# Moving the first distance table ahead of three weight-piece loads in ScalarE's program

### Which function is being tuned?

```
# x: 2 x 1024 tokens of 256 values; 8 experts, each token goes to its top 2
U      = (cond @ W_dec + b_dec)                      # per sample, rank 30
c      = x @ (U V)[:-1] + (U V)[-1]                  # conditioned tokens
logits = c @ gate_w.T
idx    = top_k(logits + lb_bias, 2)
w      = sigmoid(logits[idx]);  w = w / (sum(w) + 1e-6)
moe    = sum_e  we * (square(relu(c @ w1[e].T)) @ w2[e].T)
shared = square(relu(c @ cfc.T)) @ cproj.T
out    = x + moe + shared
```

### Which lines change?

ScalarE waited for the leading piece in DRAM (`vw_written[0]`), issued the three loads of it, and then computed the two distance tables. Now it computes the first distance table, then waits for the piece and issues the three loads, and then computes the second table. Nothing else differs.

```diff
             copy(wp[:, 1, :], vw_rest, ACT.Copy).then_inc(vw_mid, 1)
-            act.wait_ge(vw_written[0], 16 * VWR)
-            for n in range(3):
-                act.dma_start(wa[n * LANE:(n + 1) * LANE, :, :].rearrange("k (g r) h -> k g (r h)", r=VWR),
-                              vw_dram[0].rearrange("g k x -> k g x")).then_inc(w_hi_loaded, 16)
             act.wait_ge(iota_ready, 1)
             act.wait_ge(sum_ready, 1)
             for n, j in enumerate(both_j):
                 copy(away[n], iota[:, :], ACT.Abs, bias=neg_sum[:, j:j + 1], scale=2.0).then_inc(away_ready, 1)
+                if n == 0:
+                    act.wait_ge(vw_written[0], 16 * VWR)
+                    for l in range(3):
+                        act.dma_start(wa[l * LANE:(l + 1) * LANE, :, :].rearrange("k (g r) h -> k g (r h)", r=VWR),
+                                      vw_dram[0].rearrange("g k x -> k g x")).then_inc(w_hi_loaded, 16)
```

### Where does the old version spend its time?

The page is one execution under the profiler, slowest core; times in us unless marked ns, Lnnn a source line. Parts: engine busy times, 40 slices in busy tenths (PEclk is TensorE's granted clock), DMA queues, the critical chain, the costliest instruction groups (busy, mean ns, idle before and its releaser), DMA issues.

```text
span 133.2 us, 2570 instructions
## 1 busy us (share of the span) xinstructions
PE 109.5 (82%) x830; PEld 80.6 (60%) x830; DVE 62.5 (47%) x132; ACT 47.5 (36%) x81; POOL 61.8 (46%) x66
## 2 busy tenths in 40 slices
PE   0597788788549999999999999999999999997000
PEld 0133357353115476688888888888888888885000
DVE  2400125989272455584324232324327650899951
ACT  4000014141587436655545555555045553000000
POOL 8300000247777877874000587100177787757830
PEclk9999999999975569999999999999999999999965
DMA  2999999489698102769979998733228898857661
GB/s 69 364 411 414 409 408 417 186 300 350 206 275 341 41 30 98 187 182 175 346 193 291 337 377 279 228 105 134 79 82 253 246 276 243 265 158 219 189 193 57
DMA packets 25020, 31.33 MB, mean 235 GB/s; under 512 B 7664, under 2 KB 20336, under 8 KB 25008
## 3 DMA queue, kind: packets, MB, share of 16 engines
q1 hardware_dynamic: 14528, 16.55, 37.7%
q0 software_dynamic: 2816, 7.28, 18.8%
q10 hardware_dynamic: 7664, 7.34, 16.4%
HBM read 18.45 MB, written 11.47 MB: 225 GB/s over the span
## 4 chain that ended last, share of the span: by engine, by line
PE 57%; DMA 18%; SPq 5%; DVE 5%; POOL 5%; issue 3%; ACT 2%; ACTq 1%; POOLq 1%; DVEq 0%
PE y_ps L622 36%; DMA x_cols<-xT_dram 9%; PE z_ps L606 6%; PE z_ps L609 5%; POOL fin L406 5%; DMA vw_pieces<-vw_pieces_sb 3%; DMA expert_rows<-y_sb 3%; SPq L300 3%; PE sh_ps L507 3%; DMA fin<-expert_rows,slot_i 3%; PE z_ps L570 2%; ACT relus L693 1%; PE route_ps L521 1%; PE sh_ps L521 1%; DVE y_sb L823 1%
## 5 line engine op out<-in xcount | busy, mean ns | idle before, releaser
L622 PE MATMUL y_ps<-wdec_region,squares 128*128 x212 | 52.4, 392 | 0.0
L406 POOL DMA_INDIRECT fin<-expert_rows,slot_i x32 | 31.3, 978 | 34.9 <-DMA expert_rows<-y_sb 26.0
L622 PEld LDWEIGHTS y_ps<-wdec_region,squares 128*128 128x128 f32 x212 | 39.2, 195 | 4.7 <-issue 0.2
L876 DVE SCALAR_TENSOR_TENSOR squares<-z_ps,relus 128x512 f32<-128x512 f32 (+1 forms) x27 | 18.3, 679 | 30.3 <-ACT relus L706 30.3
L395 POOL DMA_INDIRECT t_sorted<-t_pieces,slot_i x24 | 23.7, 989 | 9.4 <-issue 7.0
L713 ACT ACTIVATE y_sb<-y_ps 128x512 f32<-128x512 f32 (+1 forms) x27 | 15.9, 589 | 17.5 <-PE y_ps L622 16.6
L706 ACT ACTIVATE relus<-z_ps 128x512 f32<-128x512 f32 (+1 forms) x27 | 15.9, 590 | 15.9 <-ACT y_sb L713 10.9
L606 PE MATMUL z_ps<-xt,w_major 128*128 128x128 bf16 x106 | 16.4, 228 | 0.2 <-ACT xt L698 0.2
L609 PE MATMUL z_ps<-xt,w_minor 96*128 96x128 bf16 x106 | 16.5, 228 | 0.0
L434 PE MATMUL sh_ps<-wdec_region,mu_sb 128*32 128x257 f32 x120 | 9.3, 437 | 6.2 <-DVE mu_sb L752 4.7
L606 PEld LDWEIGHTS z_ps<-xt,w_major 128*128 x106 | 10.5, 100 | 4.9 <-issue 4.0
(11 more groups left out here) (102 smaller groups left out, 97.6 us busy)
## 6 DMA issues: line engine op xcount, KB each, us to landing
expert_rows<-y_sb ACTq DMA_DIRECT2D x25, 256.0 KB, 3.4
wdec_region<-wdec_dram SPq DMA_DIRECT2D x7, 514.0 KB, 6.8
x_cols<-xT_dram SPq DMA_DIRECT2D x4, 512.0 KB, 11.2
w_sb<-w_dram SPq DMA_DIRECT2D x4, 512.0 KB, 13.6
w_sb<-xrows_dram SPq DMA_DIRECT2D x8, 256.0 KB
out_dram<-fin SPq DMA_DIRECT2D x16, 128.0 KB, 2.5
wdec_region<-w_dram POOLq DMA_DIRECT2D x2, 512.0 KB, 5.6
wdec_region<-w_dram SPq DMA_DIRECT2D x2, 512.0 KB, 6.2
```

The source lines that it names most:

```text
L406: nc.gpsimd.indirect_dma_start(out=fin[:, j, c, :], out_offset=None, in_=y_dram[g], in_offset=bass.IndirectOffsetOnAxis(ap=slot_i[:, c, j: ...
L622: last = mm(y_ps[:, n % 2, t * D:(t + 1) * D], squares[:, n % HRING, t, k * P:(k + 1) * P], w2_in[:, bass.ds(e, 1), k * D:(k + 1) * D].rea ...
L876: stt(squares[:, n % HRING, 0:count, :], z_ps[:, at_:at_ + count, 0:KD * P], 0.0, relus[:, n % 2, 0:count, :], ALU.max, ALU.mult).then_inc ...
```

### How fast was the old version?

| | before |
|---|---|
| median of three runs | 135.14 us (134.32 to 135.45) |
| the profiled execution's own time | 134.97 us |
| its span in the trace | 133.2 us |
| TensorE busy (matmuls) | 109.5 us, 82% |
| VectorE busy | 62.5 us, 47% |
| ScalarE busy | 47.5 us, 36% |
| GpSimd busy | 61.8 us, 46% |
| chain that ended last | PE 57%, DMA 18%, SPq 5%, DVE 5%, POOL 5% |

### Faster or slower?

The kernel now needs 1.3% less time.

| | before | after |
|---|---|---|
| median of 20 runs | 135.06 us | 134.72 us |
| lowest to highest | 134.18 to 137.28 us | 132.18 to 138.13 us |
| ratio of the undisturbed runs | | 0.987, 95% interval 0.9826 to 0.9914 |
| span of the profiled execution | 133.2 us | 131.8 us |

The ratio leaves out runs more than 1.5% above the fastest of their kernel, which for the change keeps 5 of 20 times, so the interval is narrower than the times are; the medians of all runs lie 0.34 us apart. Measured once more on another chip, the same change had a median of 135.12 us (10 runs) against 135.18 us (31 runs), a ratio of 1.0037 with the interval 0.9975 to 1.01. The second measurement does not repeat the 1.3% of the first, so no gain is shown. The forecast was 131.2 us.

A forecast was written before the change was run, and what follows sets the result against it. The prediction took the kernel between 31 and 40 us to be bound by the last two sorting tables. It summed 135.1 - 1.8 (tables) - 2.2 (clock) = about 131.2 us, with a range of 130.0 to 133.8 us.

The forecast's parts named there:

- The step on the table: ScalarE's wait, 31.1 to 33.0 us: first distance table fits in, second begins at 34.88 instead of 36.69 us, 1.81 us off.
- the clock stays at 1.00: TensorE around 36 to 39 us: idle cut to about 1.5 us, so full clock is kept, 2 to 3 us more.
- only the first term is left: 133.3 us: Fallback if TensorE's clock still falls: just the 1.8 us from the earlier distance tables is won.
- The stated way to no gain: Clock falls later, half speed covers second-layer matmuls, 1.8 us given back: 135.2 us; within 1% had chance 0.12.
- What is won early should reach the end: From 50 to 111 us TensorE has no gap and the final gather follows it, so early gains should last.
- the sum of the two terms: Whole kernel: 1.8 us from the tables and 2.2 us from the clock, off 135.1 us, giving about 131.2 us.
- the clock's term: Sixth set some 0.8 us shorter, more off first tile pairs until second-layer weights land near 42.4 us: 2 to 3 us.
- the tables' 1.8 us: Chain of the last two sorting tables: second distance table begins 1.81 us earlier, at 34.88 instead of 36.69 us.

The follow-up runs named there:

- with more filling: Either order with idle time filled by unread matmuls, also one behind each of the first layer's first four tiles: change 135.81 us, order of before 133.72 us.
- the change filled: The change plus unread 512-column matmuls, 3 ahead of the sixth table's matmuls and 5 ahead of the first layer: 134.7 us, ratio 0.9977.

### Why was the prediction wrong?

The forecast said: the first distance table fits into ScalarE's wait and the second starts where the first did, 1.8 us off the chain; TensorE's clock then stays at full speed, for 2.2 us more; TensorE has no gap behind 50 us, so all of it reaches the end at 131.2 us. Measured were medians of 134.72 against 135.06 us, and on another chip 135.12 against 135.18 us.

**The main cause: the low stretch of TensorE's clock was moved and not removed, onto work that runs at half speed.** This is read from one trace of each kernel. In an execution of the change comparable to the one before, the first layer of the matmuls that follow the tables starts at 39.70 us instead of 41.50 us. The granted clock (1.00 is 2.4 GHz, 0.50 is 1.2 GHz) falls at 39.74 us instead of 38.59 us and stays down for 10.24 us in both. With the change all 10.24 us of low clock (to 49.98 us) lie behind the first layer's start; before it was 7.33 us (48.83 less 41.50), and the rest fell on idle time and on the last set of table matmuls. The same work up to the second pair's second layer took 11.14 us instead of 9.59 us, so that of 1.80 us there was 0.25 us left. That the clock is what costs here is shown by filling TensorE's idle time with matmuls that nobody reads, in the order of before: the clock stayed at 1.00 behind the tables, the first layer started no earlier (41.58 us), the second pair's second layer 2.07 us earlier, and the kernel took 133.76 us against 135.18 us (ratio 0.9891, interval 0.9821 to 0.9961).

**The step on the table was right.** The table went from 31.01 to 32.89 us into the wait, the loads were issued from 33.46 us as before, and the second table began at 34.83 us instead of 36.69 us.

**The step "the clock stays at 1.00" failed.** It rested on the larger share of work between 33 and 39 us. But the change took one idle stretch (2.36 us, ahead of the fifth set of table matmuls) away, let the one ahead of the sixth set grow from 0.84 to 1.29 us, and opened one of 1.11 us behind it, until two column copies of ScalarE (39.12 us) and the last load of the weight pieces (39.50 us) were there. Before, that last one was 0.21 us, since TensorE, already slow, finished after the copies had begun. The faster tables opened a new gap at the next wait. Before, the clock fell at 38.59 us, behind the gap of 2.36 us and about 1 us of work. The page "TensorE: Matmul & The Clock Gate" of the Trainium skill says in Part 1 ("What's actually happening") that a monitor sets the clock by how busy TensorE has been recently. The trace agrees with that: the clock fell at 39.74 us, right behind two gaps of over a microsecond (36.3 to 37.6 and 38.6 to 39.7 us). How much idle time it takes, no run here tells.

**The fallback "if the clock still falls, only the first term is left: 133.3 us" failed too.** It took the low stretch as a fixed stretch of time with the work sliding forward under it at no cost. The stated way to no gain, a low stretch that moves onto dense matmuls and gives the 1.8 us back (135.2 us), is what the repeated run showed at 135.12 us; a result within 1% was given a chance of only 0.12.

**"What is won early should reach the end" failed too, and with it the sum of the two terms.** Three landings stand in the way, at which TensorE did not wait in the trace before.

- The loads of the weight pieces. In all four traces with the tables of the change and these loads, the first layer started 0.20 to 0.24 us behind the last landing (39.50 to 40.94 us). In the profiled execution this left 0.78 us of lead; the load landed 4.71 us after SyncE had begun on it at 35.77 us.
- The second-layer weights. The forecast named their landing ("near 42.4 us"; the last one is at 42.86 us in the trace before) as the place up to which the clock's term counts, and still added the tables' 1.8 us to it in full. With the clock held at 1.00 by filling in both orders, the lead of the tables is 0.89 us at the first layer and gone by the second layer of the first pair (45.58 us with the change, 45.49 us without): TensorE's program goes on behind the last landing, at 43.67 and 43.51 us, and needs 1.9 to 2.0 us from there in both. So the terms do not add. At the second pair's second layer (51.09 us before) the clock alone is worth 2.07 us (49.02 us; 48.95 us with more filling), and the clock and the tables together 2.06 us (49.03 us).
- The sorted columns. When TensorE got 1.7 us ahead, with the change and its idle time filled, it had to wait 1.68 us at 60.91 us for columns that GpSimd's scatter had not delivered, and lost its clock once more; that kernel took 135.81 us in the median.

In the repeated run of the change as it is, the second wall did not bind: at the low clock TensorE was busy with its f32 matmuls until 43.99 us, and the program had gone on at 42.88 us. The lead was lost to the clock there. With no gap in the trace before, one knows that a wait does not bind, and not how much slack it has.

**What stays open:** what decides, from run to run, where the clock falls and for how long, and so how much of the 20 times' spread it explains; only two executions of the change as it is were traced. Why the scatter began late in the trace of the change with more filling (32.15 against 30.49 us) is not shown either. The profiled execution of the change had an extra dip at 22 us, ahead of the changed code, and its second dip lasted 6.8 us. The times of the change spread from 132.18 to 138.13 us, and those of the kernel before on another chip from 133.47 to 138.25 us.

### What carries over to other kernels?

Work taken out of a wait ahead of a stretch at half clock is worth its time only if the low stretch goes or stays where it is: find the gaps that remain after the change (here 1.29 and 1.11 us) before counting on the clock, and work out what lies under the low stretch when it comes later. Two gains that end at the same landing do not add (2.07 us for the clock alone, 2.06 us for both). Where TensorE must wait anyway, a few matmuls that nobody reads can be worth more than a better order (133.76 against 135.12 us here, both beside 135.18 us before). For every microsecond of lead ask when the next transfers land, not only whether anyone waits for them today. And where a wait asks for several things, compare each one's time with the start: the name that the profile gives can be one that the program did not need.

### What did the runs show of the hardware?

- The clock fell though the longest idle stretch of TensorE near it was 1.29 us (1.29 and 1.11 us, between 36.3 and 39.7 us), and it stayed low for 10.24 us while TensorE was shown busy all the time.
- The low stretches had few lengths: 10.24 us (before, the change once more, and the change without the middle and low weight pieces), 6.8 us (the profiled change), 3.4 us (the change filled, the change with more filling at 62 us, and the early dips at 22 us).
- The first four tiles of the first layer took 0.25 us for a pair of matmuls at either clock, and pairs of the same shape 0.11 to 0.12 us later on. The trace shows TensorE's program working out one address after the other at 0.12 us each, 0.25 us a pair, early and late; only where TensorE is still busy with older matmuls do the next ones queue up and run closer together. After the wait of 1.68 us at 60.91 us the pairs came 0.25 us apart again.
- A low clock costs nothing in those first tiles. Most of its price is paid in the 512-column f32 matmuls (1.06 to 1.22 us against 0.59 to 0.69 us) and in the second layer (3.08 to 3.77 us for eight, in part at the full clock, against 1.94 us); the third pair's first layer pays a little (0.21 us a pair against 0.12 us).
